# Differential attention block: weights laid out by the host and converted group by group during batch 0

**Trace summary.** One profiled execution on the slowest core, in us unless ns is written; L12 is line 12 of the kernel. 1 busy time (PEld: TensorE's weight loads), 2 busy tenths in 40 slices (PEclk: granted clock), 3 DMA queues, 4 the chain that ended last, 5 costly groups with the idle time before them and its releaser, 6 DMA issues.

```text
span 1668.2 us, 28006 instructions
## 1 busy us (share of the span) xinstructions
PE 1508.9 (90%) x9137; PEld 892.4 (53%) x9153; DVE 1139.3 (68%) x2697; ACT 882.9 (53%) x2542; POOL 850.1 (51%) x1609
## 2 busy tenths in 40 slices
PE   1667598999999998999899998999989998999978
PEld 1443355655655555555565555555655555545644
DVE  3467777776777577766777577766777577775762
ACT  4563366535663466535663466535663466534651
POOL 2115654555546555555546554556546555554543
PEclk7778899999999999999999999999999999999989
DMA  7401244333442344333342444433353345323432
GB/s 236 168 1 29 65 85 86 67 89 80 72 91 56 91 83 89 67 91 81 63 93 56 92 83 85 68 88 80 66 87 62 84 90 89 67 58 75 71 59 75
DMA packets 384694, 134.26 MB, mean 80 GB/s; under 512 B 361730, under 2 KB 366372, under 8 KB 384548
## 3 DMA queue, kind: packets, MB, share of 16 engines
q1 hardware_dynamic: 384548, 132.46, 37.7%
HBM read 35.41 MB, written 8.39 MB: 26 GB/s over the span
## 4 chain that ended last, share of the span: by engine, by line
PE 56%; DVE 11%; ACT 10%; POOL 7%; issue 5%; DMA 4%; SPq 0%; ACTq 0%; POOLq 0%; DVEq 0%
PE ps L511 16%; PE ps L513 16%; PE ps L512 16%; DMA pT<-ph 4%; ACT pp L700 4%; PE ps L566 3%; PE ps L564 3%; PE ps L565 3%; DVE ps L1000 3%; DVE qkv L965 2%; ACT qkv L677 2%; ACT ph L709 2%; ACT on L722 1%; DVE ph L1012 1%; POOL res L1179 1%
## 5 line engine op out<-in xcount | busy, mean ns | idle before, releaser
L700 ACT ACTIVATE pp<-ps,row 128x384 f32<-128x384 f32 (+3 forms) x512 | 267.8, 523 | 297.4 <-DVE row L1000 297.3
L1188 POOL TENSOR_TENSOR row<-row,small 128x1 f32<-128x1 f32 x256 | 140.4, 549 | 431.7 <-ACT pp L700 431.7
L1000 DVE CUSTOM_DVE_ANT_0 ps<-ps,mask,ssc 128x384 f32<-128x384 f32 (+3 forms) x512 | 280.2, 552 | 48.8 <-PE ps L566 47.6
L511 PE MATMUL ps<-xT,wqkv 128*128 128x512 f16 x768 | 294.2, 383 | 3.5 <-issue 3.4
L512 PE MATMUL ps<-xT,wqkv 128*128 128x512 f16 x768 | 293.9, 383 | 0.0
L513 PE MATMUL ps<-xT,wqkv 128*128 128x512 f16 x768 | 293.7, 382 | 0.0
L511 PE MATMUL ps<-qkv,pT 128*128 128x256 f16 x640 | 177.6, 278 | 70.7 <-DMA pT<-ph 57.2
L1012 DVE SCALAR_TENSOR_TENSOR ph<-pp,small,ph 128x128 f16<-128x128 f32 (+3 forms) x256 | 152.4, 595 | 122.7 <-ACT ph L709 120.7
L965 DVE SCALAR_TENSOR_TENSOR qkv<-ps,bsc,qkv 128x512 f16<-128x512 f32 x192 | 143.4, 749 | 103.0 <-ACT qkv L677 102.0
L709 ACT ACTIVATE ph<-pp,small 128x128 f16<-128x128 f32 (+3 forms) x256 | 141.4, 552 | 127.1 <-DVE pp L1006 125.3
L511 PE MATMUL ps<-wout,heads 128*128 128x512 f16 x512 | 194.2, 379 | 0.6 <-DVE small L980 0.6
(11 more groups left out here) (138 smaller groups left out, 2972.4 us busy)
## 6 DMA issues: line engine op xcount, KB each, us to landing
xin<-in_L_attn_hidden_states SPq DMA_DIRECT2D x8, 1024.0 KB, 5.9
xres<-in_L_attn_hidden_states SPq DMA_DIRECT2D x32, 256.0 KB, 2.8
out_x<-res SPq DMA_DIRECT2D x32, 256.0 KB, 2.3
qkv<-in_L_attn_Wqkv_w SPq DMA_DIRECT2D x8, 512.0 KB, 7.5
vbias<-in_L_attn_Wqkv_b SPq DMA_DIRECT2D x32, 128.0 KB, 3.2
heads<-in_L_attn_Wqkv_w SPq DMA_DIRECT2D x8, 512.0 KB, 11.6
pT<-ph SPq DMA_TRANSPOSE x256, 2.8
qkv<-in_L_attn_out_w SPq DMA_DIRECT2D x4, 512.0 KB, 6.1
```

Of the source, the lines that this page charges most:

```text
L511: mm(out, ah, bh, start=start and j == 0, stop=False)
L700: run(out, sc_ps[u][:, m, 0:w], ACT.Exp, bias=ebias[:, u, m:m + 1], scale=-1.0, accum_out=psum_l[:, n % 6, m:m + 1]).then_inc(exp_done, 1)
L1000: nc.vector.tensor_tensor_reduce(sc, sc, mask[:, S - w:S], ssc[:, c:c + 1], BIG, ALU.add, ALU.min, ebias[:, u, m:m + 1]).then_inc(max_done, 1)
```

**Timings so far.**

| what | us |
|---|---|
| median of 3 runs | 1665.67 (1665.34 to 1667.69) |
| the profiled execution | 1670.03, span 1668.2 |
| TensorE matmul busy | 1508.9 (90%) |
| VectorE busy | 1139.3 (68%) |
| ScalarE busy | 882.9 (53%) |
| GpSimd busy | 850.1 (51%) |

**Computes.**

```python
# x: (8, 512, 512) f32; Wqkv_w: (4096, 512); out_w: (512, 2048); ffn weight: (512, 512)
xn = layernorm(x)
qkv = xn @ Wqkv_w.T + Wqkv_b            # 16 q heads, 8 k heads, 8 v heads of 128
p1 = softmax(causal(q[..., 0] @ k[..., 0] * 128 ** -0.5))   # 8 pairs of heads, 2 share one k/v
p2 = softmax(causal(q[..., 1] @ k[..., 1] * 128 ** -0.5))
o  = (p1 - lam * p2) @ v                # lam: scalar from four lambda vectors
o  = o * rsqrt(mean(o * o) + eps) * subln_w * (1 - LAMBDA_INIT)
s  = o @ out_w.T + out_b
g  = silu(quant4(xn) @ quant4(ffn_w).T + ffn_b)   # blocks of 32, power-of-two scale, rounded
out = x + s * g
```

**Modification.** The host program hands over the projection weight already turned (contraction on the partitions), in 16 tiles of 256 columns in the order k, q, q, v of each group; the output weight turned in 8 tiles; the biases as columns; the four lambda vectors in one row. All transposes of weights, the identity and the GpSimd all-reduce are gone: a bound on the norm is a sum over partitions, by a product with ones on TensorE (kind "norm"), and one scale holds for a tile of 256 columns. Tiles 0 to 4 are converted in front of the main loop, tiles 5 to 15 at the steps of `W_SPLIT`, the output weight at steps 24 to 31 of batch 0; squares and norms at `SQ_STEP` and `NORM_STEP`. Raw tiles land in the SBUF place of the next tile's halves. The rounding of x of batch 0 and of the gate weight is cut into 32 parts: 12 in the setup, 2 a step in steps 1 to 10. The kind "warm", idle products, exists in TensorE's loop but `SETUP` has none.

```diff
-W_STEP = 5
-NORM_AT = {7: range(NT)}
+WT = 4 * G
+OP = OC // 2
+SQ_STEP = {8: 0, 9: 1, 10: 2, 11: 3, 12: 6, 13: 7, 14: 8, 15: 9, **{WT + p: 13 + p for p in range(OP - 1)}, WT + OP - 1: 21}
+LOAD_O = {**{p: 10 + p for p in range(OP - 1)}, OP - 1: 19}
+NORM_STEP = {2: 5, 3: 11, 4: 23}
+W_SPLIT = {5: 0, 6: 1, 7: 3, 8: 6, 9: 7, 10: 9, 11: 11, 12: 13, 13: 14, 14: 15, 15: 17}
+PARTS = ((0, 1), (2, 3), (4,), (5,))
+SETUP_PARTS = 12
+def part_at(c):
+    return None if c < SETUP_PARTS else (1 + (c - SETUP_PARTS) // 2, ("maxima", "projected")[(c - SETUP_PARTS) % 2])
+OUT_SPLIT = {p: 24 + p for p in range(OP)}
+def norm_at(b, s):
+    return (range(NT) if s == 7 else ()) if b else (range(s - 9, s - 8) if 9 <= s < 13 else ())
...
-def setup_order():
-    order = [("w", n) for n in range(8)]
-    i = 0
-    for n in range(8, WB):
-        order.append(("w", n))
-        if n % 3 == 2 and n >= 14:
-            order.append(("fill", i))
-            i += 1
-    return order + [("fill", m) for m in range(i, len(PROLOGUE))] + [("scores", 0)] + [("o", n) for n in range(OB)] \
-        + [("ahead", 0)]
+SETUP = [("norm", 0), ("norm", 1), ("fill", 0), ("fill", 1), ("fill", 2), ("fill", 3), ("fill", 4),
+         ("scores", 0), ("fill", 5), ("fill", 6), ("scores", 1), ("norm", 2), ("fill", 7)]
...
+        def w_src(t):
+            if t == WT - 1:
+                return heads[:, 7168:8192]
+            return wqkv[:, t + 1].rearrange("p s a n -> p (s a n)").bitcast(F32)
...
-            sp.dma_start(xin[:], x_v[0]).then_inc(ld_x, 16)
+            for k in range(NT):
+                sp.dma_start(xin[:, k, :], x_v[0, :, k, :]).then_inc(ld_x0[k], 16)
...
+            def norms(bank, i):
+                lo, hi = ((0, 1), (1, 4), (4, 8), (8, 12), (12, 16), (16, 18))[i]
+                pe.wait_ge(su_in, i + 1)
+                return mm(bank[:, 0:hi - lo], one.broadcast_to([P, P]), wnorm[:, lo:hi], start=True, stop=True)
...
             for kind, n in SETUP:
                 if kind == "norm":
                     norms(ps[:, 6 + n % 2, :], n).then_inc(su_norm, 1)
                 elif kind == "warm":
                     for _ in range(n):
                         mm(sc_ps[0][:, 0, :], mask[:, 0:P], mask[:], start=True, stop=True)
...
-                m = n + (WB if kind == "o" else 0)
-                pe.wait_ge((ld_w if kind == "w" else ld_ow)[n // 2], 16)
-                wait(pe, su_free, m - (SETUP_BANKS - 1))
-                for c in range(4):
-                    last = tr(setup_bank(m)[:, c * P:(c + 1) * P], slot(kind, n // 2)[:, n % 2, c * P:(c + 1) * P], ident)
-                last.then_inc(su_pe, 1)
...
+            def square(t):
+                act.wait_ge(ld_w[t] if t < WT else ld_ow[t - WT], 16)
+                wait(act, su_sq, t)
+                run(dump, w_src(t) if t < WT else o_src(t - WT), ACT.Square, accum_out=wsq[:, t:t + 1]).then_inc(su_sq, 1)
+            def w_high(t):
+                act.wait_ge(su_scale, (0, 1, 1, 1)[t] + 1 if t < 4 else t // 4 + 2)
+                wait(act, w_lo, t)
+                run(w_part(t, 0), w_src(t), ACT.Copy, scale=scl[:, t:t + 1]).then_inc(w_hi, 1)
...
+            def w_low(t):
+                dve.wait_ge(w_hi, t + 1)
+                stt(out=w_part(t, 1), in0=w_src(t), scalar=scl[:, t:t + 1], in1=w_part(t, 0),
+                    op0=ALU.mult, op1=ALU.subtract).then_inc(w_lo, 1)
+            def o_low(p):
+                dve.wait_ge(o_hi, p + 1)
+                stt(out=o_part(p, 1), in0=o_src(p), scalar=subs[:, p % 2:p % 2 + 1], in1=o_part(p, 0),
+                    op0=ALU.mult, op1=ALU.subtract).then_inc(o_lo, 1)
...
+                if b == 0:
+                    for t in range(5, WT):
+                        if W_SPLIT[t] == s:
+                            w_low(t)
+                    for p in range(OP):
+                        if OUT_SPLIT[p] == s:
+                            o_low(p)
...
+        "wqkv": w[rows].reshape(WT, E, NC, P).transpose(0, 3, 2, 1),
+        "bcol": _np.concatenate([b[rows].reshape(2 * WT, P), sub.reshape(2, P)]).T,
+        "ow": o.transpose(0, 2, 3, 1, 4).reshape(OP, P, 2, HID),
```

More of the change, by code:

```diff
@@ L93, in schedule, with x_split @@
         steps[FFN_AT[k]].append(("ffn", 0, k))
+    for g, step in NORM_STEP.items():
+        if not has_prev:
+            steps[step].insert(0 if g == G else len(steps[step]), ("norm", g, 0))
     return steps
 PROLOGUE = [(kind, 0, j) for kind, j in PROJ]
-X_SPLIT = {14: 0, 16: 1, 18: 2, 19: 3}
+WT = 4 * G
[8 more added lines that the diff above has]
+    return None if c < SETUP_PARTS else (1 + (c - SETUP_PARTS) // 2, ("maxima", "projected")[(c - SETUP_PARTS) % 2])
+WQ_STEP = {k: part_at(16 + 4 * k + 3)[0] for k in range(NT)}
+AQ_STEP = WQ_STEP[NT - 1] + 2
+OUT_SPLIT = {p: 24 + p for p in range(OP)}
+def x_split(b, s):
+    return {14: 0, 16: 1, 18: 2, 19: 3}.get(s)
+def norm_at(b, s):
+    return (range(NT) if s == 7 else ()) if b else (range(s - 9, s - 8) if 9 <= s < 13 else ())
 X_TURN = {21: 0, 22: 1}
-Fill = namedtuple("Fill", "kind g j n hi v ffn gate out bank prev")
+Fill = namedtuple("Fill", "kind b g j n hi v ffn gate out bank prev")
 def plan():
@@ L233, in build @@
         xh = [gate[:, k, :].bitcast(F16).rearrange("p (s h) -> p s h", s=2) for k in range(NT)]
[L234 to L238, removed]
+        spare = heads[:, 6144:6656]
+        dump = heads[:, 6656:7168].bitcast(BF16)
+        bcol, bsq = spare[:, 0:34], spare[:, 64:98]
+        bsum, wsq, wnorm, scl = [spare[:, 128 + 32 * t:152 + 32 * t] for t in range(4)]
+        lamv, bound = spare[:, 256:264], spare[:, 288:296]
         bsc = sb("bsc", [P, G, 8], F32)
-        ssc = sb("ssc", [P, 16], F32)
+        ssc = sb("ssc", [P, 8], F32)
         small = sb("small", [P, 24], F32)
@@ L277, in build @@
         ld_w = [sem(f"ld_w{n}") for n in range(16)]
-        ld_ow = [sem(f"ld_ow{n}") for n in range(8)]
+        ld_ow = [sem(f"ld_ow{n}") for n in range(OP)]
+        ld_x0 = [sem(f"ld_x0{k}") for k in range(NT)]
         ld_fw = sem("ld_fw")
@@ L412, in _ @@
                 transpose_x(0, j)
-            for n in range(4, 16):
-                load_w(n)
+            for t in range(4, 8):
+                load_w(t)
             for j in range(2):
@@ L417, in _ @@
             sp.dma_start(gate[:], fw_d.rearrange("(k p) h -> p k h", p=P)).then_inc(ld_fw, 16)
[L418 to L424, removed]
+            for t in range(8, 12):
+                load_w(t)
             def transpose_p(n):
@@ L579, in attend @@
                                  for k in range(i + 1)]).then_inc(pv_done, 1)
[L582 to L587, removed]
+            pe.wait_ge(consts, 6)
+            for kind, n in SETUP:
+                if kind == "norm":
+                    norms(ps[:, 6 + n % 2, :], n).then_inc(su_norm, 1)
+                elif kind == "warm":
+                    for _ in range(n):
+                        mm(sc_ps[0][:, 0, :], mask[:, 0:P], mask[:], start=True, stop=True)
+                elif kind == "fill":
                     if n == 0:
@@ L764, in layer_norm @@
                     .then_inc(xn_done, 1)
+            layer_norm(0, 0)
+            x_hi(0)
+            layer_norm(1, 1)
+            x_hi(1)
+            square(0)
+            act.wait_ge(su_lam, 1)
+            run(lamv[:, 2:4], lamv[:, 0:2], ACT.Exp).then_inc(su_exp, 1)
+            for k in (2, 3):
+                layer_norm(k, k)
+                x_hi(k)
+            w_high(0)
+            for t in range(1, 4):
+                square(t)
+            w_high(1)
+            fill(FIRST[0])
+            w_high(2)
+            fill(FIRST[1])
+            w_high(3)
+            fill(FIRST[2])
+            square(4)
+            fill(FIRST[3])
+            square(5)
+            fill(FIRST[4])
+            exps(0, 1)
+            exps(0, 0)
+            square(6)
+            fill(FIRST[5])
+            square(7)
+            for a in range(1, AHEAD):
+                exps(a, 1)
+                p_hi(a - 1)
+                exps(a, 0)
+            fill(FIRST[6])
+            w_high(4)
+            fill(FIRST[7])
             for n in range(NSTEPS):
@@ L784, in _ @@
                     fill(f)
[L785 removed]
+                for k in norm_at(b, s if b else s - 1) if b + 1 < B else ():
                     layer_norm(k, (b + 1) * NT + k)
[L787 to L788 removed]
+                if x_split(b, s) is not None and b + 1 < B:
+                    x_hi((b + 1) * NT + x_split(b, s))
+                if b == 0:
+                    for t in range(8, 24):
+                        if SQ_STEP[t] == s:
+                            square(t)
+                    for t in range(5, WT):
+                        if W_SPLIT[t] == s:
+                            w_high(t)
+                    for p in range(OP):
+                        if OUT_SPLIT[p] == s:
+                            o_high(p)
             square_o(NSTEPS - 1)
@@ new lines, in o_squares, with scales @@
+            def o_squares():
```

(123 more changed lines are left out.)

411 lines of the change are left out of this document (138 added, 273 removed).

**Effect.** The edit saved 3.0% of the run time.

The kernel takes 1618.39 us (median of 4 runs, 1613.94 to 1621.89) against 1666.68 us before in the same comparison: 0.9698 of the time, 95% interval 0.9656 to 0.974, some 48 us less. The profiled execution has a span of 1617.8 us (before 1668.2).

The account below looks back on a forecast made before the run. The start was taken as bound by a chain, not one engine, and batch 0's later three groups as becoming VectorE-bound. Sum: 1665.7 - 58 - 25 + 24 = 1607; predicted 1608 us, range 1592 to 1627.

Parts of the forecast that it names:

- Front shorter by 58 us: Before the first attention step: about 28 us to turn x, then 38 with waits, so it starts at 66, minus 58.
- Transposes and VectorE's low halves as the old bottleneck: Old front: weights pass TensorE, ScalarE and VectorE piece by piece; transposes waited 32.6 us for VectorE's low halves.
- First group of batch 0 shorter by 25 us: Batch 0, first group: most rounding leaves or spreads, VectorE falls from 58.8 to about 46, 56 us for 81.
- Later three groups longer by 24 us, bound by VectorE at 138 us: Batch 0, later groups: sixteen halves, scales and rounding raise VectorE from 86.69 to about 125 us; 114 becomes about 138.
- Later batches unchanged: Batches after batch 0 keep their 187 us each (72.5 and 114.5).
- The strongest way to the other side: Batch 0: conversions collide with maxima, doubling step waits, adding 70 us; start gains only 50, ending at 1680; slower 0.02.
- The cold start of the projections: In the front: projections starting cold cost 0.63 against 0.38 us per product, a few us, included in the start.

**Why the forecast of the sum was nearly right, and its reasons only in part.**

**The main cause of the gain.** The kernel gets faster (1666.68 to 1618.39 us) because the stretch in front of the first attention step, where TensorE is busy for half of the time (59.9 of the first 124.3 us), is 63.5 us shorter (135.34 to 71.86 us), while the weight conversions and the rounding that moved from there into batch 0, or were spread within it, make its steps 0 to 31 only 21.6 us longer (183.4 to 205.0). A batch has 32 steps in four groups of eight; converting a piece of weights means its square on ScalarE, a high half on ScalarE and a low half on VectorE. At step 31 that leaves 41.9 us, in three parts, none of which is the whole:

- TensorE's transposes and GpSimd's all-reduce taken out, the visible parts of the change: 13.2 us, and only when both go. The kernel before with host layout alone had its first step 5.2 us later, with the new norm bound alone 4.7 us earlier, with both 13.2 us earlier (1644.74 us).
- The output weight's conversion moved to the end of batch 0, with the new order, tile width and spread rounding: 18.9 us less in front (122.18 to 103.27), 25.8 less in the first group, 27.7 more from step 8 to 31, together 16.9. No run separates these.
- Eleven of the sixteen projection tiles deferred: 11.8 us. The new kernel with these tiles converted in front again reached its first step 31.4 us later and took 1628.88 us: they cost 31.4 us in front and 19.6 inside batch 0.

The output weight's conversion stood late in the old front. In the old trace its low halves are the last long piece ahead of the first step of batch 0:

```profile
109.36 0.16 DVE L899 TENSOR_TENSOR pT<-pT 128x1 f32<-128x1 f32 x1 [5.34 <-POOL pT L1173]
111.33 12.92 DVE L913 SCALAR_TENSOR_TENSOR wout<-ps,small,wout 128x256 f16<-128x256 f32 x32 [0.39 <-ACT wout L669]
```

**The time.** Forecast were 1608 us in a range of 1592 to 1627; measured were 1618.39. Direction and range held, the gain was 48 us instead of 58. Part of that is luck. Batch 0 and the front together gained 41.9 us by the marks where the sum had 59, and another 8.5 came from the seven later batches, which the forecast had left unchanged; without them the time would lie at the upper edge of the range.

**Front shorter by 58 us.** Measured 63.5. The size was nearly right: it had been added up from what must stay in front, about 28 us until the activations are turned and 38 behind that. In the new trace TensorE's first projection starts at 22.01 us, six before the 28 assumed. The main loop opens at 52.99 us with the scores of step 2 (124.65 before), 13 us ahead of the 66 forecast, and then waits 5.8 us for a low half; the first attention product moves from 129.57 to 64.66 us.

**Transposes and VectorE's low halves as the old bottleneck.** Forecast was that the weights' passage through three engines bounds the front, with the transposes' 32.6 us of waiting for low halves as its sign. For the transposes that reading failed. The wait only says that the transposes were ahead of their consumer. With host layout alone, which takes them away, the first step came 5.2 us later. As far as the runs tell, the front was held by several chains of about the same length: the all-reduce on GpSimd, which the forecast does not price, then the squares and high halves in ScalarE's one queue with a low half behind each. Each hid the others, which is why single removals gave little or nothing and the pair gave more than the sum (13.2 against 4.7 less 5.2). No run shortens ScalarE's part, so that one is read from the timelines alone.

**First group of batch 0 shorter by 25 us.** Measured 18.3 (76.99 to 58.71 us). With all projection tiles in front the same group took 51.22 us, 25.8 less than before: the effect of the moved and spread rounding, with the layer norm of the next batch gone from step 7, comes to the whole 25 us when no tile is converted there. The tiles and the scale set that land in it give back 7.5 us, and these the sum had charged at too little: it counted three low halves in this group, and the kernel has five (one of them ahead of the first mark). VectorE was busy there for 52.0 us, not 46.

**Later three groups longer by 24 us, bound by VectorE at 138 us.** This is the term that failed, in size and in mechanism: measured are 39.9 us more (106.4 to 146.3 us from step 8 to step 31). VectorE was busy for 114.1 of the 151.4 us from 125.4 to 276.8, not nine tenths; it got 28 us of work more, not the 38 of the forecast, with fourteen low halves and not sixteen, and still the stretch came out longer. What bounds these steps is a chain that crosses engines in their queues' order: maxima on VectorE, exponentials on ScalarE, a high half on ScalarE, its low half on VectorE, then the next maxima. The chain of work that ended last says so by itself (130.6 to 276.8 us after, shares by line):

```profile
by line: issue 12.2%; ACT pp L694 7.9%; DVE wout L907 7.0%; ACT wout L662 5.9%; ACT qkv L671 5.4%; DVE ps L1004 4.5%; ACT ph L703 4.0%; ACT heads L652 3.6%; DVE qkv L962 3.5%; DVE wqkv L902 3.5%; DMA xT<-gate 3.1%; ACT wqkv L657 2.9%; PE ps
```

The low halves (L907, L902), the high halves (L662, L657) and the squares (L652) are 22.9% of it, 33 of 146 us; the same steps of the kernel before (212.3 to 318.7 us) had 60% of that chain on six lines of TensorE's products. Two runs bear it out: with the deferred low halves computed twice step 31 came 23.6 us later for 24 added, with the high halves twice 15.4 later for 22 added. So a piece costs its 1.28 us on VectorE and, from step 24 on, its 1.15 us on ScalarE as well, not the larger of the two. Of the 28.3 us more from step 8 to 24, 12.1 are the projection tiles there (90.47 us without them, 102.60 with); the other 16.2 came with the rest of the rounding, the layer norm now at steps 9 to 12 and the eight squares of the output weight, which no run takes apart; the chain has 5.3 us of squares from step 8 on. From step 24 to 31 the 11.5 us are the output weight's halves and what they wait for: VectorE idled 8.0 us for the high halves. TensorE was busy for 118.5 us from step 8 to 31, against 99.2 before, for nearly the same products at a granted clock of 0.89 against 1.00; how much of the 39.9 us that is, no run shows.

**Later batches unchanged.** In the profiled runs the seven later batches took 8.5 us less (1326.86 to 1318.32 us) with the same instructions. The other six kernels, with this part alike, took 1314 to 1323 us there, so the kernel before is the long one; it shows a granted clock of 0.98 from 1208 to 1645 us, against 1.00 from 1160 to 1595 after. This is not the profiled run alone: with host layout alone batch 0 ended 5.2 us later, and yet all its four runs (1658.77 to 1662.76 us) were shorter than the seven of the kernel before beside them (1665.30 to 1672.67). That the lower clock late in the run belongs to the old front is not shown; why it falls stays open.

**The strongest way to the other side** was conversions that collide with the maxima and add 70 us to batch 0 while the start gains 50. The collision is real, but it cost 39.9 us in steps 8 to 31, less the 18.3 won in the first group: 21.6 us over batch 0 and not 70, for a start that gained 63.5.

**The cold start of the projections** was taken as small and is. TensorE, 6.90 us idle before the second norm product, ran the first projections at half of its speed, 0.63 us each, and the later ones at 0.38; from the timeline of the kernel after:

```profile
21.10 0.58 PE L536 MATMUL ps<-heads,small 128*128 128x3 f32 x2 [6.90 <-DVE heads L869]
...
27.09 0.63 PE L527 MATMUL ps<-xT,wqkv 128*128 128x512 f16 x1
27.51 0.45 PE L528 MATMUL ps<-xT,wqkv 128*128 128x512 f16 x1
27.80 0.38 PE L529 MATMUL ps<-xT,wqkv 128*128 128x512 f16 x1
...
59.59 0.58 PE L527 MATMUL ps<-xT,wqkv 128*128 128x512 f16 x1 [5.77 <-DVE wqkv L902]
```

Cold they start 0.43 us apart and then 0.22; for the 13 slow ones that is 2.8 us at most. The profile's granted clock reads 1.00 for this first stretch (22.0 to 27.5 us), so its level is taken from the durations. A second cold stretch stands at the opening of the main loop: after 5.77 us of waiting for a low half twelve projections run at about 0.63 us again, here with a granted clock of 0.50 from 59.5 to 65.0 us (1.2 GHz) and 0.98 from 65.0 to 70.0 (2.4 GHz). The Trainium skill, TensorE: Matmul & The Clock Gate, section "What's actually happening", has the same two levels of the clock, and the trace agrees. Idle products that would keep the clock up were not tried.

**What to carry to other kernels.**

When a setup keeps several engines half busy, one engine's long waits do not name the bottleneck; ask for each what it would wait for next if the wait went away. Moving one-time work into a stage with idle engines pays the difference between its serial price in front and its price in the chain there (31.4 against 19.6 us for eleven tiles here). In this kernel that second price was set by the order of producer and consumer in the engines' queues, not by the busiest engine's share: steps in which VectorE was three quarters busy still charged for every microsecond added to it. And add up a forecast by stretches, then compare it by stretches: here the total was right within 11 us while one term was short by 16.

**What the runs showed of the hardware.**

GpSimd's all-reduce of 128x8 numbers has a record of 0.39 us, but it stands between two gaps. The timelines of GpSimd and of VectorE before:

```profile
26.64 0.20 POOL L1152 TENSOR_TENSOR pT<-pT 128x8 f32<-128x8 f32 x1
32.55 0.39 POOL L1153 PARTITION_ALL_REDUCE pT<-pT  x1 [5.71 <-issue]
42.35 1.68 POOL L1150 TENSOR_TENSOR pT<-pT,small 128x8 f32<-128x8 f32 x1 [9.40 <-issue]
```

```profile
33.08 0.16 DVE L866 TENSOR_TENSOR pT<-pT 128x1 f32<-128x1 f32 x1 [9.24 <-POOL pT L1153]
```

From the last input to the next instruction of the same queue 15.5 us pass. VectorE has the result sooner, 6.4 us after the last input started (26.64 to 33.08 us). With the product with ones, in the kernel that has only the norm bound changed, VectorE began to copy the result out of PSUM 0.86 us after the start of the input's instruction (24.74 to 25.60 us). The Trainium skill, GPSIMD Engine Reference, section "Engine selection", puts a reduction along the partitions on GpSimd rather than VectorE; for a sum this small the measurement favours TensorE, though the exchange alone moved the first step by only 4.7 us.

Tiny instructions of VectorE can last until GpSimd's running one ends. VectorE and GpSimd after:

```profile
53.62 1.26 DVE L822 TENSOR_SCALAR heads<-heads 128x4 int32<-128x4 int32 x1
```

```profile
53.60 1.26 POOL L1170 TENSOR_TENSOR xin<-xin,res 128x512 f32<-128x512 f32 x1
```

Both end at 54.9 us; the median of this instruction is 0.17. It works the other way round too: a 128x1 product of GpSimd that starts 0.43 us after a low half on VectorE lasts until that ends, at 244.6 us, where its mean in steps 8 to 31 of the kernel before was 0.28 us (and 0.58 after):

```profile
243.28 1.29 DVE L907 SCALAR_TENSOR_TENSOR wout<-wout,small 128x1024 f16<-128x1024 f32 x1 [0.28 <-ACT wout L662]
```

```profile
243.71 0.90 POOL L1220 TENSOR_TENSOR row<-row 128x1 f32<-128x1 f32 x1 [0.69 <-ACT ps L707]
```

The Trainium skill, SBUF — State Buffer, section "Who interferes with whom", says that the two engines share a port pair and that whoever has it keeps it for a whole instruction while the other is blocked; by that rule, the trace agrees. Such waits cost time here: three tiny instructions of one set of scales (L822, L889 and L892, from 53.62 us on) take 1.26, 1.10 and 1.19 us where they take 0.17, 0.16 and 0.22 for the next set in the kernel with all tiles in front, and they stand ahead of the low half for which TensorE waits 5.77 us.
